# The last eight of 64 chunks convolved as two batches of four, in a pre-activation filter block

**Trace summary.** How to read it: one execution, slowest core, us unless ns; L and a number is a source line. 1 busy time by engine, 2 the same in 40 slices (tenths; PEclk the granted TensorE clock), 3 DMA queues, 4 the chain that set the end, 5 groups by cost and what they waited for, 6 DMA issues and landing times.

```text
span 324.8 us, 6901 instructions; the slowest of 8 cores (322.7 to 324.8 us)
## 1 busy us (share of the span) xinstructions
PE 260.1 (80%) x3112; PEld 125.3 (39%) x3112; DVE 167.9 (52%) x243; ACT 178.6 (55%) x167; POOL 1.8 (1%) x6
## 2 busy tenths in 40 slices
PE   0200002899999999999999999999999999999971
PEld 0000002733334444444444444444445544444451
DVE  0677979803333555555555554444444444555464
ACT  1300000077777677676777667776777777677720
POOL 0100000000000000000000000000000000000000
PEclk9999999999999999999999999999999999999999
DMA  7999999700000144495176118522851392149127
GB/s 163 306 350 326 342 327 304 251 2 0 2 0 2 67 126 135 128 243 216 67 159 231 67 74 211 215 86 69 193 199 65 82 261 115 65 97 293 70 87 302
DMA packets 12125, 51.13 MB, mean 157 GB/s; under 512 B 1344, under 2 KB 1344, under 8 KB 10176
## 3 DMA queue, kind: packets, MB, share of 16 engines
q1 hardware_dynamic: 11952, 50.34, 49.4%
q10 hardware_dynamic: 144, 0.36, 0.5%
HBM read 33.91 MB, written 16.78 MB: 156 GB/s over the span
## 4 chain that ended last, share of the span: by engine, by line
PE 75%; DMA 18%; ACT 3%; DVE 1%; issue 1%; DVEq 0%; SPq 0%
PE yps L366 33%; PE hps L354 33%; DMA image<-x 18%; PE zps L387 7%; PE hps L398 2%; ACT hid L216 1%; ACT ysb L226 1%; DVE image L305 1%; DVE image L297 1%; PE hps L387 0%; ACT ysb L230 0%; DVEq L83 0%; DVE image L308 0%; SPq L167 0%; DVEq L302 0%
## 5 line engine op out<-in xcount | busy, mean ns | idle before, releaser
L216 ACT ACTIVATE hid<-hps,small 128x1024 f32<-128x1024 f32 x128 | 142.6, 1115 | 120.6 <-PE hps L354 120.6
L366 PE MATMUL yps<-hid,small 64*64 64x512 f32 x1024 | 136.2, 590 | 2.5 <-ACT ysb L226 2.5
L354 PE MATMUL hps<-image,small 64*64 64x512 f32 x1024 | 136.3, 589 | 0.4 <-ACT hid L216 0.4
L297 DVE STREAM_TRANSPOSE image<-ysb 128x512 f32<-128x512 f32 x64 | 62.5, 1050 | 132.8 <-ACT ysb L226 130.3
L366 PEld LDWEIGHTS yps<-hid,small 64*64 64x64 f32 x1024 | 43.0, 132 | 70.4 <-issue 69.6
L354 PEld LDWEIGHTS hps<-image,small 64*64 64x64 f32 x1024 | 44.1, 133 | 50.8 <-issue 48.2
L318 DVE BATCH_NORM_STATS2 stats<-image 128x6 f32<-128x512 f32 x64 | 39.4, 680 | 16.7 <-DMA image<-x 16.7
L398 PE MATMUL hps<-wconv 128*64 128x128 f32 x38 | 8.6, 423 | 41.7 <-DMA image<-x 41.7
L387 PEld LDWEIGHTS zps<-image,wconv 64*64 64x64 f32 x928 | 29.5, 133 | 13.8 <-issue 13.8
L226 ACT ACTIVATE ysb<-yps,small 128x1024 f32<-128x1024 f32 x31 | 34.3, 1107 | 0.1
L387 PE MATMUL zps<-image,wconv 64*64 64x128 f32 x928 | 31.4, 269 | 0.0
(11 more groups left out here) (26 smaller groups left out, 12.1 us busy)
## 6 DMA issues: line engine op xcount, KB each, us to landing
image<-x SPq DMA_DIRECT2D x15, 1024.0 KB, 12.5
image<-xo SPq DMA_DIRECT2D x24, 512.0 KB, 9.9
out<-image SPq DMA_DIRECT2D x23, 512.0 KB, 3.8
sums<-xo SPq DMA_DIRECT2D x8, 512.0 KB, 9.5
out<-sums SPq DMA_DIRECT2D x8, 512.0 KB, 4.1
image<-x SPq DMA_DIRECT2D x1, 512.0 KB, 12.1
image<-x SPq DMA_DIRECT2D x2, 256.0 KB, 8.5
out<-image SPq DMA_DIRECT2D x2, 256.0 KB, 3.8
```

What stands on the lines that cost most here:

```text
L216: nc.scalar.activation(hid[:, u % KEPT], hps[:, u % 2], ACT.Gelu, bias=b1[:, u % SETS:u % SETS + 1]).then_inc(gelu_done, 1)
L297: V.transpose(turned(TWO * j + a), ysb[:, j % 2, a]).then_inc(transposed, 1)
L354: last = T.matmul(hps[there, u % 2, i], w1[own, s * C:(s + 1) * C], image[own, TWO * j + a], start=True, stop=True)
L366: last = T.matmul(yps[own, h], w2[there, s], hid[there, u % KEPT, i], start=s == 0, stop=s == SETS - 1)
```

**Old kernel.**

- time, median of 3 (lowest): 325.15 us (324.63 us)
- the profiled execution: its time, span of its slowest core: 326.7 us, 324.8 us
- span of the eight cores: 322.7 to 324.8 us
- PE busy, matmul: 260.1 us (80% of the span)
- PEld busy, weight loads, which overlap matmuls: 125.3 us (39%)
- ACT busy: 178.6 us (55%)
- DVE busy: 167.9 us (52%)
- chain that ended last: PE 75%, DMA 18%, ACT 3%, DVE 1%

**Task.**

```python
x = x + conv(gn(x))          # x: (8, 64, 256, 256)

def gn(v):                   # 32 groups of 2 channels, over all pixels
    return (g - mean(g)) / sqrt(var(g) + 1e-5)

def conv(x):
    h = gelu(einsum('bchw,oc->bohw', x, w1) + b1)     # 64 -> 256
    y = einsum('bchw,oc->bohw', h, w2) + b2           # 256 -> 64
    # each 4 x 4 patch of each channel: rfft2, times that channel's
    # complex weights, irfft2 - a 16 x 16 matrix for each channel
    return irfft2(rfft2(patches(y)) * w)
```

**Change tried.** The batches are now seven of eight chunks and two of four. A group of the small batches holds 32 products of 64 columns in place of 16 of 128; there are two such groups to a batch and still 32 groups in all. Groups 25 to 29 stand behind the second or fourth set of the last three pairs (`BEHIND`), which leaves groups 30 and 31 for the end, into the two halves of `hps`. VectorE's additions follow the same table.

```diff
+SIZES = [8] * 7 + [4] * 2
+FIRSTS = [sum(SIZES[:b]) for b in range(len(SIZES))]
+EACH = 2
+GROUPS = CHUNKS // EACH
+WIDTH = NI * CW
+BEHIND = {(n + 4, 3): n for n in range(25)}
+BEHIND.update({(29, 1): 25, (29, 3): 26, (30, 1): 27, (30, 3): 28, (31, 1): 29})
...
+        def batch_of(n):
+            b = max(b for b in range(len(SIZES)) if FIRSTS[b] <= EACH * n)
+            many = WIDTH // (SIZES[b] * BLK * NI) * HALVES
+            return b, many, (n - FIRSTS[b] // EACH) * many
...
         def z_of(n):
-            return (hps[:, 0], hps[:, 1], yps[:], zps[:])[n - FIRST_LAST] if n >= FIRST_LAST else zps[:]
+            return hps[:, n - GROUPS + EACH] if n >= GROUPS - EACH else zps[:]
...
             for j in range(COUPLES):
-                n = j - BATCH // TWO - 1
-                if 0 <= n:
-                    add_x(n)
+                if (j - 1, SETS - 1) in BEHIND:
+                    add_x(BEHIND[j - 1, SETS - 1])
                 if j + AHEAD < COUPLES:
                     normalize(j + AHEAD)
+                if (j, 1) in BEHIND:
+                    add_x(BEHIND[j, 1])
                 transpose(j)
-            for n in range(FIRST_LAST - 1, BATCHES * GROUPS):
+            for n in range(len(BEHIND), GROUPS):
                 add_x(n)
...
             def convolve(n):
-                b, g = divmod(n, GROUPS)
-                if g == 0:
-                    pe.wait_ge(transposed, BATCH * (b + 1))
-                if 1 <= n < FIRST_LAST:
+                b, many, from_ = batch_of(n)
+                columns = SIZES[b] * BLK
+                if from_ == 0:
+                    pe.wait_ge(transposed, FIRSTS[b] + SIZES[b])
+                if 1 <= n < GROUPS - EACH:
                     pe.wait_ge(z_added, n)
-                if n == LAST:
-                    pe.wait_ge(z_added, FIRST_LAST)
                 z = z_of(n)
-                for j in range(GROUP):
+                for j in range(many):
                     m, h = divmod(j, HALVES)
                     for i in range(NI):
...
-                n = j - BATCH // TWO
-                if s == SETS - 1 and 0 <= n:
-                    convolve(n)
-            pe.wait_ge(ycopied, CHUNKS)
-            for n in range(FIRST_LAST, BATCHES * GROUPS):
+                if (j, s) in BEHIND:
+                    convolve(BEHIND[j, s])
+            for n in range(len(BEHIND), GROUPS):
                 convolve(n)
```

More of the change, by code:

```diff
@@ L25 @@
 CH, CL = C // SQ, SQ
[L26 to L30, removed]
-HALVES = 2
[L32 to L35, removed]
+SIZES = [8] * 7 + [4] * 2
+FIRSTS = [sum(SIZES[:b]) for b in range(len(SIZES))]
+HALVES = 2
+BATCH_COLUMNS = CW // BLK
+WIDTH = NI * CW
+EACH = 2
+GROUPS = CHUNKS // EACH
+PLACES = 8
+OWN = 4
+LAST = GROUPS - 1
 STAT = 6
@@ L97, in program @@
         ysb = sb("ysb", [P, 2, TWO, CW])
-        sums = sb("sums", [P, GROUPS, NI, CW])
+        sums = sb("sums", [P, OWN, NI, CW])
         wconv = sb("wconv", [P, CL, C])
@@ L124, in program @@
         x_in = [sem(f"x_in{n}") for n in range(IN_FLIGHT)]
-        xo_in = [sem(f"xo_in{n}") for n in range(SUMS)]
-        x_out = [sem(f"x_out{n}") for n in range(SUMS)]
+        xo_in = [sem(f"xo_in{n}") for n in range(PLACES)]
+        x_out = [sem(f"x_out{n}") for n in range(PLACES)]
         scaled_ready = sem("scaled_ready")
@@ L145, in turned @@
             return image[:, c].rearrange("p (l b) -> p b l", b=BLK)
+        def batch_of(n):
+            b = max(b for b in range(len(SIZES)) if FIRSTS[b] <= EACH * n)
+            many = WIDTH // (SIZES[b] * BLK * NI) * HALVES
+            return b, many, (n - FIRSTS[b] // EACH) * many
         def channel(b, l, i):
-            return image[i * C:(i + 1) * C, b * BATCH:(b + 1) * BATCH, l * BLK:(l + 1) * BLK]
+            return image[i * C:(i + 1) * C, FIRSTS[b]:FIRSTS[b] + SIZES[b], l * BLK:(l + 1) * BLK]
         def z_of(n):
-            return (hps[:, 0], hps[:, 1], yps[:], zps[:])[n - FIRST_LAST] if n >= FIRST_LAST else zps[:]
+            return hps[:, n - GROUPS + EACH] if n >= GROUPS - EACH else zps[:]
         def sum_of(n):
-            b, g = divmod(n, GROUPS)
-            first = (b - 2) * BATCH + g * EVERY
-            return image[:, first:first + EVERY] if b >= 2 else sums[:, g]
+            first = EACH * (n - PLACES)
+            return image[:, first:first + EACH] if n >= PLACES else sums[:, n % OWN]
         block = ctx.enter_context(nc.Block())
@@ L169, in load_sums @@
             def load_sums(n):
-                sp.dma_start(sum_of(n), xo[:, n]).then_inc(xo_in[n % SUMS], 16)
+                sp.dma_start(sum_of(n), xo[:, n]).then_inc(xo_in[n % PLACES], 16)
             for piece in range(IN_FLIGHT):
@@ L177, in _ @@
                 load(piece)
-            for n in range(GROUPS):
+            for n in range(OWN):
                 load_sums(n)
@@ L182, in _ @@
                 sp.wait_ge(z_added, n + 1)
-                sp.dma_start(out[:, n], sum_of(n)).then_inc(x_out[n % SUMS], 16)
-                if 1 <= n <= GROUPS:
+                sp.dma_start(out[:, n], sum_of(n)).then_inc(x_out[n % PLACES], 16)
+                if 1 <= n <= OWN:
                     sp.wait_ge(x_out[n - 1], 16)
-                    load_sums(n - 1 + GROUPS)
-                if n % GROUPS == GROUPS - 1:
-                    for m in range(n + GROUPS + 1, min(n + 2 * GROUPS, LAST) + 1):
+                    load_sums(n - 1 + OWN)
+                if n % OWN == OWN - 1:
+                    for m in range(n + OWN + 1, min(n + 2 * OWN, LAST) + 1):
                         load_sums(m)
@@ L193, in _ @@
                 sp.wait_ge(z_added, LAST + 1 + i)
-                sp.dma_start(out[:, LAST, i], sum_of(LAST)[:, i]).then_inc(x_out[LAST % SUMS], 16)
-            for k in range(SUMS):
-                sp.wait_ge(x_out[k], 16 * ((LAST + 1) // SUMS + (NI - 1 if k == LAST % SUMS else 0)))
+                sp.dma_start(out[:, LAST, i], sum_of(LAST)[:, i]).then_inc(x_out[LAST % PLACES], 16)
+            for k in range(PLACES):
+                sp.wait_ge(x_out[k], 16 * (GROUPS // PLACES + (NI - 1 if k == LAST % PLACES else 0)))
         @block.gpsimd
@@ L301, in add_x @@
                 dve.wait_ge(z_ready, n + 1)
-                dve.wait_ge(xo_in[n % SUMS], 16 * (n // SUMS + 1))
+                dve.wait_ge(xo_in[n % PLACES], 16 * (n // PLACES + 1))
                 part = sum_of(n)
@@ L371, in convolve @@
             def convolve(n):
-                b, g = divmod(n, GROUPS)
-                if g == 0:
-                    pe.wait_ge(transposed, BATCH * (b + 1))
-                if 1 <= n < FIRST_LAST:
+                b, many, from_ = batch_of(n)
[3 more added lines that the diff above has]
+                if 1 <= n < GROUPS - EACH:
                     pe.wait_ge(z_added, n)
-                if n == LAST:
-                    pe.wait_ge(z_added, FIRST_LAST)
                 z = z_of(n)
-                for j in range(GROUP):
+                for j in range(many):
                     m, h = divmod(j, HALVES)
                     for i in range(NI):
-                        l = g * GROUP + j
-                        last = T.matmul(z[h * C:(h + 1) * C, i, m * N:(m + 1) * N],
-                                        wconv[i * C:(i + 1) * C, l], channel(b, l, i), start=True, stop=True)
+                        last = T.matmul(z[h * C:(h + 1) * C, i, m * columns:(m + 1) * columns],
+                                        wconv[i * C:(i + 1) * C, from_ + j], channel(b, from_ + j, i),
+                                        start=True, stop=True)
                 last.then_inc(z_ready, 1)
@@ L447 @@
         smalls[:len(a), sum(PARTS[:n]):sum(PARTS[:n + 1])] = a
-    tiled = np.asarray(x).reshape(B, CH, CL, BATCHES, BATCH, PATCH, NI, BLK, 2, PATCH)
-    placed = tiled.transpose(0, 6, 1, 2, 3, 4, 7, 5, 9, 8).reshape(B, P, CHUNKS, CW)
-    turned = np.asarray(x).reshape(B, CH, GROUPS, GROUP // HALVES, HALVES, BATCHES, BATCH, PATCH, NI, BLK, 2, PATCH)
-    other = np.arange(BATCH) ^ 1
-    turned = turned.copy()
-    turned[:, :, :, :, :, :, :, :, 1] = np.take(turned[:, :, :, :, :, :, :, :, 1], other, axis=6)
-    onto = turned.transpose(0, 4, 1, 7, 11, 10, 5, 2, 8, 3, 6, 9).reshape(B, P, BATCHES * GROUPS, NI, CW)
+    tiled = np.asarray(x).reshape(B, CH, CL, CHUNKS, PATCH, NI, BLK, 2, PATCH)
+    placed = tiled.transpose(0, 5, 1, 2, 3, 6, 4, 8, 7).reshape(B, P, CHUNKS, CW)
+    other = np.arange(CHUNKS) ^ 1
+    crossed = tiled.copy()
+    crossed[:, :, :, :, :, 1] = np.take(tiled[:, :, :, :, :, 1], other, axis=3)
+    onto = []
+    for first, size in zip(FIRSTS, SIZES):
+        twos = BATCH_COLUMNS // size
+        part = crossed[:, :, :, first:first + size].reshape(B, CH, -1, twos, HALVES, size, PATCH, NI, BLK, 2, PATCH)
+        onto.append(part.transpose(0, 4, 1, 6, 10, 9, 2, 7, 3, 5, 8).reshape(B, P, size // EACH, NI, CW))
+    onto = np.concatenate(onto, axis=2)
```

(18 more changed lines are left out.)

**Estimate beforehand.** The prediction took TensorE to set the loop's pace, with additions and stores filling the tail. Loop 3.0 us more and tail 2.5 us less made net 0.5 us more: 325.7 us, range 323.4 to 329.5.

**After the run.** Run time stayed within half a per cent, up by 0.25%.

The changed kernel takes 325.79 us (median; 325.28 to 326.00), the kernel before 324.87 us beside it. The ratio is 1.0025, 95% interval 1.0015 to 1.0035: slower by a quarter of a per cent, about 0.8 us, which is no change by the 2% that counts here. (Ratios compare undisturbed executions; a few disturbed ones of 350 us and more still count in the medians of the experiments, so kernels are compared by their ratios.)

A forecast was written before the change was run, and what follows sets the result against it.

The forecast's parts named there:

- The forecast net: Whole kernel: longer loop against shorter tail, 0.5 us more; chance 0.92 for a time within 2%.
- The loop: Loop over pairs, paced by TensorE: 0.87 + 2 x 1.2 - 0.4 + 0.1 = 3.0 us more.
- Groups 28 and 29: Moved into the loop, each with 64 loads and 64 matmuls: 1.2 us each, sized from the loads.
- The strongest way to slower: Loads can't overlap products in a quadrant: 3.0 us a group, 332.7 us; chance 0.06 for slower by over 2%.
- A wait of TensorE of 0.40 us for the last GELU: In the loop: a group now fills this wait, taking 0.4 us off the added loop time.
- The wait for the one PSUM tile: In the loop: group 27 waits for group 26's addition, about 0.1 us.
- The end: Tail after the last transpose: 7.9 us against 10.4, 2.5 us less.
- The additions: Tail: two groups of 1.2 us, 0.4 us of starts, 1.3 us split addition; end 4.1 us after last transpose, not 6.0.
- The stores behind the last addition: Tail: the store behind the last addition, with less queued ahead, takes 3.8 us instead of 4.4.

**Why the prediction was right, and which of its terms were not.**

**The main cause.** The change moves TensorE's work out of an end that the additions and stores set into a loop that TensorE sets, and the two sides nearly cancel. Means over eight cores: the last transpose ends 3.70 us later after the first product (254.06 instead of 250.37 us), and the end behind it is 3.05 us shorter (7.48 instead of 10.53 us). That leaves 0.65 us; the runs show a ratio of 1.0025, interval 1.0015 to 1.0035. With the small batches kept and the groups put back to their old places, the 3.6 us in the loop went away, so they come from the places alone; the end grew by 3.7 us, and the time stayed (ratio to the kernel before 1.0032). Of these 3.7 us some 0.9 are a trickle of the stores that was longer than in the kernel before and whose cause is open, so what the places save at the end is less well shown than what they cost in the loop.

**The time.** Forecast 325.7 us and no change that matters; measured 325.79. The forecast net was 0.5 us more, the measured one 0.8. The structure held: a longer loop against a shorter end. That the number came within 0.1 us is luck: the loop was forecast 0.7 us too short and the end 0.55 us too long, and the forecast counted from 325.15 us, where the kernel before took 324.87 us beside the changed one.

**The loop: forecast 3.0 us more, measured 3.7.** Three terms were off.
- Groups 28 and 29 were sized at 1.2 us each, from weight loads about 22 ns apart. They cost 0.93 us each: 64 loads hide behind 64 products of 64 columns almost wholly. The strongest way to slower, a load that can't overlap its product (3.0 us a group), did not happen.
- A wait of TensorE of 0.40 us for the last GELU was credited as filled. It was idle time of the weight loads alone; the products around it ran without a gap (24 in 2.61 us, 0.87 us for each eight). The credit was false.
- The wait for the one PSUM tile that the groups in the loop share was sized at 0.1 us, once. It came three times, ahead of groups 25, 27 and 29, and cost 0.92 us: VectorE adds a group behind the pair's transposes, and a group two sets later needs that addition. With the three additions put ahead of the transposes the loop shortened by 0.92 us and the time fell to a ratio of 0.9992 (0.9982 to 1.0002). The sum of work alone is 0.87 + 2 x 0.93 = 2.73 us; with the waits it is 3.65, against 3.70 measured. These waits make the difference between level and slower.

**The end: forecast 2.5 us less, measured 3.05.** The additions were forecast to end 4.1 us after the last transpose and end after 4.32 on the mean, from 3.70 to 4.81. The forecast left out the clock. After TensorE had waited 2.75 us for the last transposes, the granted clock fell on six of eight cores, from 1.00 to a mean of 0.57 to 0.70 over the last two groups, and they took up to 3.44 us instead of some 2. With ten products that nobody reads in that wait the clock stayed at 1.00 on all cores, and the additions ended after 3.70 us everywhere. The Trainium skill, page "TensorE: Matmul & The Clock Gate", section "What's actually happening", says that the throttled state is the default and activity releases it; the trace agrees, with 1.00 where products filled the wait and 0.50 behind the unfilled one, though two cores kept 1.00 there as well. The loss by the clock was worth little, though: without it the stores ended 0.51 us later behind the additions, and the time only went from a ratio of 1.0025 to 1.0019, inside the intervals. The stores behind the last addition were forecast at 3.8 us and took 3.16, 1.09 us less than before instead of 0.6: two stores stand at the end and no longer five, which had run in one stretch at 400 GB/s. The saving in the stores was undersized.

**What would have made it a gain.** With the additions ahead of the transposes and the wait filled, the same placement takes 323.97 us, ratio 0.9979 (0.9968 to 0.9991): 0.2% less than the kernel before, clear of the noise, but far from 2%.

**What to carry to other kernels.**

Work that is moved out of an end into a loop costs its full price where its engine sets the loop's pace; first ask what the end really waits for, here additions and five stores in a row. When two groups share one tile at half the distance, follow the other engine's order: the addition that frees the tile must not stand behind work that has time. Idle time of weight loads isn't idle time of TensorE, since loads run ahead of products; look at the products' own gaps.

**What the runs showed of the hardware that was not expected.**

- The instructions of products of 64 columns on four 64 x 64 tiles, each with its own weight load, came every 14.5 ns on the mean (64 in 0.93 us), at almost the same columns per time as 128 columns with half the loads (32 in 0.87 us). The Trainium skill, page "TensorE: Matmul & The Clock Gate", section "Wait — 56ns, not 53.3ns?", gives about 25 ns as the least from start to start, however small a product is. Over the four tiles together these rows go below it, and there the measurement decides; on each tile alone the instructions are 58 ns apart (16 in 0.93 us), above it.
- The same wait of TensorE did not lower the clock of every core: in the changed kernel two of eight kept 1.00 through the last groups (these took 1.21 us of the chain) while the others fell, four of them only 0.5 to 1.1 us after products had begun again. In the kernel before two of eight fell after a wait of only 1.95 us, 0.3 to 0.5 us after products had begun again (3.45 and 3.19 us of the chain for the first two groups of the end; elsewhere they were done in 1.98 us).
- At the end the stores of a core move some 400 GB/s in a row, and earlier additions don't end them earlier: with the small batches in the old places the last addition ended 5.64 us after the last transpose, in the kernel before 6.28 us, and yet the span ended later behind that transpose, 11.14 us against 10.53. A last trickle of 24 GB/s, on the mean 0.9 us longer than in the kernel before, is more than that difference; what held it up was not singled out.
